# Spread weights of every second chunk: a ScalarE copy and a GpSimd product in place of VectorE's

**Profiler page.** One profiled execution on the slowest core, in us unless ns is written; L12 is line 12 of the kernel. 1 busy time (PEld: TensorE's weight loads), 2 busy tenths in 40 slices (PEclk: granted clock), 3 DMA queues, 4 the chain that ended last, 5 costly groups with the idle time before them and its releaser, 6 DMA issues.

```text
span 1010.1 us, 17584 instructions
## 1 busy us (share of the span) xinstructions
PE 905.1 (90%) x6518; PEld 726.9 (72%) x6518; DVE 749.1 (74%) x2343; ACT 210.6 (21%) x356; POOL 285.4 (28%) x95
## 2 busy tenths in 40 slices
PE   7999999899899958938988988988989989989778
PEld 5657787577789747726877877877877876877667
DVE  2663327634235798998998988998988989989982
ACT  0343213423112312320040040030130230220100
POOL 0123112231210425661441441440521521711600
PEclk9999999999999978978999999999999999999989
DMA  9800110001220400000000000000000000000000
GB/s 350 343 1 7 41 47 0 0 0 47 80 92 1 188 0 2 11 1 22 11 2 22 12 3 22 12 1 23 11 3 22 11 6 17 11 12 12 1 11 12
DMA packets 13954, 37.18 MB, mean 37 GB/s; under 512 B 1840, under 2 KB 10672, under 8 KB 12592
## 3 DMA queue, kind: packets, MB, share of 16 engines
q1 hardware_dynamic: 12864, 35.66, 9.5%
q10 hardware_dynamic: 1008, 0.42, 0.2%
HBM read 28.99 MB, written 7.08 MB: 36 GB/s over the span
## 4 chain that ended last, share of the span: by engine, by line
DVE 41%; PE 37%; issue 15%; POOL 3%; ACT 2%; DMA 0%; POOLq 0%; ACTq 0%; DVEq 0%; SPq 0%
PE ps L715 9%; PE ps L733 6%; DVE top_i L1143 5%; PE ps L876 5%; DVE arena L1220 4%; PE ps L861 4%; DVE arena L1218 4%; DVE arena L1221 3%; PE ps L863 3%; DVE top_v L1136 3%; PE ps L774 3%; DVE pick L1155 3%; DVE arena L1219 2%; DVE arena L1161 2%; DVE arena L1165 2%
## 5 line engine op out<-in xcount | busy, mean ns | idle before, releaser
L876 PE MATMUL ps<-arena 128*128 128x256 f32 x1152 | 274.9, 390 | 5.7 <-DVE arena L1237 4.9
L475 POOL TENSOR_TENSOR exps<-row_exp,exps_in 128x64 f32<-128x64 f32 x18 | 189.8, 10547 | 240.3 <-DVE exps_in L1152 240.3
L876 PEld LDWEIGHTS ps<-arena 128*128 128x128 f32 x1152 | 214.5, 193 | 34.0 <-DVE arena L1231 7.3
L762 PE MATMUL ps<-arena,down_w 128*128 128x256 f16 x1440 | 163.0, 274 | 0.0
L762 PEld LDWEIGHTS ps<-arena,down_w 128*128 128x128 f16 x1440 | 141.7, 98 | 22.9 <-issue 5.1
L861 PE MATMUL ps<-arena 128*128 128x64 f16 x1152 | 93.7, 205 | 69.8 <-DVE arena L1221 60.3
L586 ACT ACTIVATE arena<-ps,act_scale 128x512 f32<-128x512 f32 x120 | 82.4, 687 | 332.8 <-PE ps L762 332.2
L861 PEld LDWEIGHTS ps<-arena 128*128 128x128 f16 x1152 | 84.8, 106 | 89.0 <-issue 47.0
L1231 DVE TENSOR_TENSOR arena<-arena,ps 128x512 f32<-128x512 f32 x144 | 93.6, 685 | 37.5 <-PE ps L863 30.7
L715 PE MATMUL ps<-arena 128*128 128x384 f32 x336 | 111.4, 487 | 4.4 <-ACT arena L540 4.4
L715 PEld LDWEIGHTS ps<-arena 128*128 128x128 f32 x336 | 62.6, 190 | 47.1 <-ACT arena L540 6.8
(11 more groups left out here) (125 smaller groups left out, 1005.5 us busy)
## 6 DMA issues: line engine op xcount, KB each, us to landing
arena<-in_patches SPq DMA_DIRECT2D x4, 1152.0 KB, 13.3
down_w<-in_down SPq DMA_DIRECT2D x1, 4096.0 KB, 31.9
arena<-in_up SPq DMA_DIRECT2D x1, 4096.0 KB, 12.3
arena<-in_patches SPq DMA_DIRECT2D x6, 384.0 KB, 14.9
resid_dram<-arena SPq DMA_DIRECT2D x6, 384.0 KB, 2.6
feat_dram<-arena SPq DMA_DIRECT2D x6, 384.0 KB, 2.8
feat<-feat_dram SPq DMA_DIRECT2D x9, 256.0 KB, 3.3
arena<-resid_dram SPq DMA_DIRECT2D x18, 128.0 KB, 2.1
```

The lines of the kernel that those rows point to most:

```text
L475: pool.tensor_tensor(exps[:, :], row_exp[:, :], exps_in[:, :], ALU.pow).then_inc(s_e, 1)
L762: ins = nc.tensor.matmul(ps[:, q % 2, b * GT:(b + 1) * GT], down_parts[:, 2 * q + b, w, c * EA:(c + 1) * EA], feat_parts[par][:, x, c * GT ...
L876: ins = nc.tensor.matmul(ps[:, 7, r * DIM:(r + 1) * DIM], acts[:, par, b, r * P:(r + 1) * P], up_w[:, b, :], start=(b == 0), stop=(b == EB ...
```

**Timings so far.**

- median of 3 runs: 1011.5 us (1011.43 to 1012.26)
- profiled execution: 1012.0 us, span 1010.1 us
- PE busy: 905.1 us (90%)
- DVE busy: 749.1 us (74%)
- POOL busy: 285.4 us (28%)
- ACT busy: 210.6 us (21%)

**Task.**

```python
h = tok(x, W, b)                            # 2304 tokens x 256
h = h + attn(layernorm(h), ...)             # gated scan and MLP
x = layernorm(h)                            # the expert layer reads this
q = batchnorm(x @ w_q); sim = q . keys      # 8 heads, 2 x 64 keys
scores, experts = top 8 of (top 8 of sim[0]) x (top 8 of sim[1])   # of 4096 experts
a = gelu_new(x . down_embed[experts])
a = softmax(scores) * a                     # a weight for each pick
h = h + sum(a * up_embed[experts])
```

**Change tried.** Chunks 1, 3, 5 and 7 of each tile's spread go to the second PSUM bank as before. ScalarE now copies each of them into one of two SBUF buffers, and GpSimd multiplies the copy into `acts`; VectorE keeps chunks 0, 2, 4 and 6. The two halves of `spread_free` become three semaphores: TensorE waits for VectorE's product (even) or ScalarE's copy (odd) before it overwrites a bank, and for both engines' products before `up`. The new calls stand in the program order of ScalarE and GpSimd as the diff shows.

```diff
@@ -166,6 +166,7 @@
         up_w = carve(EB, DIM)
         feat_parts = [carve(2, DC * GT, dt=F16)]
         res_row = [carve(DIM)]
+        spread_copy = carve(2, 512)
         assert at[0] <= acts_at
         at[0] = acts_at
         acts = carve(2, EB, GT)
@@ -307,7 +308,9 @@
         s_vf = sem("turned_free")
         s_oh = sem("onehots_ready")
         s_g = sem("spread_ready")
-        s_gf = sem("spread_free")
+        s_gf = sem("even_spread_multiplied")
+        s_gc = sem("odd_spread_in_sbuf")
+        s_gp = sem("odd_spread_multiplied")
         s_o = sem("expert_out_ready")
         s_of = sem("expert_out_free")
         s_st = [sem("stored0"), sem("stored1")]
@@ -474,6 +477,17 @@
                 pool.wait_ge(s_ex, T + 1)
                 pool.tensor_tensor(exps[:, :], row_exp[:, :], exps_in[:, :], ALU.pow).then_inc(s_e, 1)
 
+            def products(i, par, r):
+
+                pool.wait_ge(s_a, 16 * i + 16 + 2)
+                for n in range(4):
+                    ch = 2 * n + 1
+                    pool.wait_ge(s_gc, (2 * i + r) * 4 + n + 2)
+                    a = acts[:, par, :, r * P:(r + 1) * P].rearrange("p b (m t) -> p m b t", m=2)[
+                        :, :, :, ch * 8:(ch + 1) * 8]
+                    g = spread_copy[:, n % 2, :].rearrange("p (t m b) -> p m b t", m=2, b=EB)
+                    pool.tensor_tensor(a, a, g, ALU.mult).then_inc(s_gp, 1)
+
             def split_features(i, par):
 
                 pool.wait_ge(s_fhi, i)
@@ -491,6 +505,8 @@
             split_features(1, 1)
             exps_step(0)
             exps_step(1)
+            products(0, 0, 0)
+            products(0, 0, 1)
             with pool.Fori(SPLIT_FIRST, BQ) as q:
                 split_table(q)
             split_features(2, 0)
@@ -498,11 +514,17 @@
             exps_step(3)
             with pool.Fori(1, NBLK - 2, 2) as i:
                 for n in range(2):
+                    products(i + n, 1 - n, 0)
+                    products(i + n, 1 - n, 1)
                     split_features(i + n + 2, 1 - n)
                     exps_step(2 * (i + n) + 2)
                     exps_step(2 * (i + n) + 3)
+            products(NBLK - 2, 1, 0)
+            products(NBLK - 2, 1, 1)
             exps_step(TILES - 2)
             exps_step(TILES - 1)
+            products(NBLK - 1, 0, 0)
+            products(NBLK - 1, 0, 1)
 
 
         @block.scalar
@@ -574,6 +596,13 @@
                         ACT.Copy)
                 ins.then_inc(s_tv, 1)
 
+            def copy_spread(i, r):
+
+                for n in range(4):
+                    act.wait_ge(s_g, (2 * i + r) * 8 + 2 * n + 2)
+                    act.wait_ge(s_gp, (2 * i + r) * 4 + n + 1)
+                    nc.scalar.activation(spread_copy[:, n % 2, :], ps[:, 3, :], ACT.Copy).then_inc(s_gc, 1)
+
             def split_features(i, par, loads):
 
                 act.wait_ge(s_f2[par], loads)
@@ -620,7 +649,9 @@
             gelus(1, 1, SPLIT_FIRST, TURN_FIRST, 1.0 / X_SCALE)
             copy_turned(0)
             gelus(1, 1, TURN_FIRST, BQ, 1.0 / X_SCALE)
+            copy_spread(0, 0)
             copy_turned(1)
+            copy_spread(0, 1)
             with act.Fori(SPLIT_FIRST, BQ) as q:
                 split_table(q)
             split_features(2, 0, 32)
@@ -629,7 +660,9 @@
             gelus(2, 0, TURN_AT, AHEAD, back)
 
             def full_block(i, par, loads):
+                copy_spread(i, 0)
                 copy_turned(2 * i + 1)
+                copy_spread(i, 1)
                 if loads is not None:
                     split_features(i + 2, par, loads)
                 gelus(i + 1, 1 - par, AHEAD, AHEAD + TURN_AT, back)
@@ -642,7 +675,9 @@
                 for n in range(2):
                     full_block(i + n, 1 - n, i * 8 + (24 if n == 0 else 40))
             full_block(NBLK - 2, 1, None)
+            copy_spread(NBLK - 1, 0)
             copy_turned(TILES - 1)
+            copy_spread(NBLK - 1, 1)
 
 
         @block.tensor
@@ -825,7 +860,9 @@
 
             pe.sem_inc(s_simf, 1)
             pe.sem_inc(s_vf, 1)
-            pe.sem_inc(s_gf, 2)
+            pe.sem_inc(s_gf, 1)
+            pe.sem_inc(s_gc, 1)
+            pe.sem_inc(s_gp, 2)
             pe.sem_inc(s_of, 2)
 
             def sim(i, par, tiles):
@@ -854,7 +891,7 @@
                 for ch in range(PAIRS // 8):
                     if ch == 0:
                         pe.wait_ge(s_oh, 2 * i + r + 1)
-                    pe.wait_ge(s_gf, (2 * i + r) * 8 + ch + 1)
+                    pe.wait_ge(s_gc if ch % 2 else s_gf, (2 * i + r) * 4 + ch // 2 + 1)
                     for p in range(8):
                         tt = ch * 8 + p
                         o = ps[:, 2 + ch % 2, p * 2 * EB:(p + 1) * 2 * EB]
@@ -869,7 +906,8 @@
             def up(i, par, r, first, end):
                 if first == 0:
 
-                    pe.wait_ge(s_gf, (2 * i + r) * 8 + 8 + 2)
+                    pe.wait_ge(s_gf, (2 * i + r) * 4 + 4 + 1)
+                    pe.wait_ge(s_gp, (2 * i + r) * 4 + 4 + 2)
 
                     pe.wait_ge(s_of, 2 * i + r + 2)
                 for b in range(first, end):
@@ -1223,11 +1261,11 @@
             def products(i, par, r):
 
                 dve.wait_ge(s_a, 16 * i + 16 + 2)
-                for ch in range(PAIRS // 8):
+                for ch in range(0, PAIRS // 8, 2):
                     dve.wait_ge(s_g, (2 * i + r) * 8 + ch + 1)
                     a = acts[:, par, :, r * P:(r + 1) * P].rearrange("p b (m t) -> p m b t", m=2)[
                         :, :, :, ch * 8:(ch + 1) * 8]
-                    g = ps[:, 2 + ch % 2, :].rearrange("p (t m b) -> p m b t", m=2, b=EB)
+                    g = ps[:, 2, :].rearrange("p (t m b) -> p m b t", m=2, b=EB)
                     V.tensor_tensor(a, a, g, ALU.mult).then_inc(s_gf, 1)
 
             def final(i, r):
```

**Outcome.** Slower: a run takes 0.53% more time than it did.

The changed kernel took 1017.24 us (median of 4 runs, 1014.52 to 1019.09) against 1011.46 us before (1011.3 to 1012.26): a ratio of 1.0053, 95% interval 1.003 to 1.0077, so 3.0 to 7.8 us slower. The profiled execution took 1014.52 us, span 1012.7 us, the shortest of the four.

The account below looks back on a forecast made before the run. The prediction took the once-met opening and the block loop to matter, with VectorE busy nearly all the loop and TensorE having little slack: 1011.5 + 14 (opening) - 6 (loop) + 1 (tail), about 1020.5 us, range 1011 to 1032.

Parts of the forecast that it names:

- The opening, +14 us forecast: Opening of the expert stage, met once: table splitting queued later, +12 us, and GpSimd's first products waiting, +2 us.
- The queue behind the second tile of block 0: Opening: down-table splitting queues behind that tile's copies and products, so VectorE goes on at about 447, not 435.3: +12 us.
- GpSimd free for the splitting: Opening: GpSimd free at about 409.5 us, after VectorE's products of block 0's second tile end at 409.4.
- GpSimd's first products: Opening: they wait for an earlier exponential, holding back the first up and turn_picks: +2 us.
- The products were estimated at 1.3 us: Each GpSimd product: 1.3 us, twice the 0.68 us of 256 elements.
- The loop, -6 us forecast: Loop over blocks: shorter second tile and less contention in hots, about -0.9 us a block, -6 us over seven blocks.
- GpSimd's feature split: Loop: it leaves hots, giving up to 0.9 us a block, of which about 0.5 returns as contention elsewhere.
- The halved products: Loop: VectorE loses four of eight 0.69 us products a tile; only about 0.6 us of each block's second tile leaves the path.
- TensorE's later `up`: Loop: up starts about 1.3 us later, inside the 2.11 us that TensorE waits.
- The tail, +1 us forecast: Tail: the up there stands behind the last GpSimd product, adding about 1 us.
- The sum: Whole kernel: 1011.5 + 14 - 6 + 1, about 1020.5 us; slower given 0.85.
- The way to not slower: Loop: hots contention vanishes, both tiles shorten, 2 us a block repays the opening, about 1011 us; faster 0.09, same 0.06.

Follow-up runs that it names:

- the 991.05 us execution: Profiled execution of the changed kernel with all products of the first and last block on VectorE, blocks 1 to 7 shared; median 994.38 us.

**Why the prediction was right, and which of its sums were not.**

**The main cause.** The kernel became 5.8 us slower because the new copies and products of block 0 stand ahead of the table splitting in the program order of ScalarE and GpSimd, and the exponentials that VectorE needs stand behind that splitting. With block 0 alone put back on VectorE the kernel took 995.07 us, 22 us less than the changed kernel's 1017.24 and 1.7% less than the kernel before; 17.5 us of this are the opening's in the two traces. The loop itself became faster by more than was forecast, and paid most of the opening back.

**The opening, +14 us forecast: right in kind, too small.** Between the first and the third building of one-hot rows the trace lost 17.75 us. The queue behind the second tile of block 0 was put at 12 us and took 13.9; it took 12.9 with that tile alone shared. VectorE's wait for the exponentials grew from 1.98 to 14.72 us. The prediction had GpSimd free for the splitting when VectorE's products of that tile end; it was free 2.4 us later, at 413.01 against 410.62 us. GpSimd's first products, waiting for an earlier exponential and holding back the first `up`, were put at 2 us and took 3.9 (3.8 with the first tile alone shared). The products were estimated at 1.3 us and took 1.53. TensorE's granted clock also fell behind the wait, which the sum had no term for: over 385 to 412 us it was 0.90 against 0.99 before.

**The loop, -6 us forecast: the term that was mis-sized.** It gave back 14.5 us over the 13 tiles that follow, about 2.2 us a block and not 0.9. Two steps of that sum were too small.
- GpSimd's feature split, a 128x512 subtraction once a block, no longer stands beside `hots`, VectorE's building of one-hot rows. This was counted at 0.9 us a block with 0.5 returning elsewhere. Nothing returned: VectorE's sum of pairs, which had slowed from 0.69 to 1.20 us beside GpSimd in the opening, stayed at 0.69 in every block of the loop. The kernel before with only this split delayed took 1001.5 us, 9 us less. Of the 10.7 us that its loop saved in the trace, 5.8 are the 0.96 us that one VectorE product had been slowed by in each of six blocks, 3.4 go with fewer tiles lengthened by TensorE's half clock (three in place of six), and 1.5 are open. With block 0 on VectorE, putting the split back beside `hots` raised the time from 995.1 to 1004.7 us, and the loop's part in the trace by 5.8, with four such tiles in both.
- The halved products were counted at 0.6 us for the second tile and next to nothing for the first. At full clock the making and multiplying of a tile's eight chunks (its spread) shortened from 5.74 to 5.03 us. Between the two kernels with the split late, the stretch from the second tile's `hots` to the next then lost 0.7 us (49.99 to 49.30), and that from the first tile's 0.21 (19.58 to 19.37), where the next building of one-hot rows waits behind TensorE's last chunk.

Of the 14.5 us then about 5.8 are the feature split, 6 the products (0.92 us in six and a half blocks), and about 1 the clock (6 spreads lengthened at 1.2 GHz became 4). Some 1.5 us are not assigned.

**That TensorE's later `up` would be absorbed: right.** The prediction had the `up` start about 1.3 us later, inside a wait of TensorE. It waited 19.6 us in all for GpSimd's products, and its waits for one-hot rows fell from 60.3 to 41.9. With the last product of each first tile put back on VectorE these waits were gone, and the loop took 473.4 us as against 473.3.

**The tail, +1 us forecast: right in kind.** It took 1.6 us more from the last building of one-hot rows to the end, and 1.6 less again with the last block on VectorE.

**The sum.** +14 - 6 + 1 made +9; in the profiled execution it was +17.75 - 14.46 + 2.0, from a first `hots` that was 2.65 us early, and over the runs +5.8 us. Both large terms were too small, and their errors offset each other: that the total came so near is in part luck. With the loop as it was and the opening as forecast the sum would have been about 1012 us. The forecast of slower rested on the opening's term, which was sound. The way to not slower that it named (both tiles shorten, contention does not return, 2 us a block) is what the loop did; it fell short of the opening, which had grown as well.

**What to carry to other kernels.**

Before work is moved to an idle engine, read what already stands in that engine's queue behind the new instructions, and who waits for it: an engine that is idle for 72% of the span was on the path once, and that one place took back the gain of the whole loop. Use such a change only in the stretch where it pays; here the loop alone shared, with block 0 left as it was, turned 5.8 us slower into 16.7 faster. When two engines' neighbouring instructions both run long in one tile and short in another, try a wait that keeps them apart before anything is moved: one wait gave 9 us here, with 5.8 us of the trace's gain in the slowed product itself.

**What the runs showed of the hardware that was not expected.**

- VectorE's product of two operands in SBUF (128x4096, 16-bit) took 2.29 us alone and 3.25 beside GpSimd's feature split, which took 1.16 alone and 2.1 to 3.0 beside it. VectorE's products with one operand in PSUM took 687 ns beside GpSimd's and 685 without. The Trainium skill, "GPSIMD Engine Reference", section "1. Specifications", says that the two engines share an SBUF interface, and that VectorE's instructions contend for it when they have two SBUF inputs or run in a two-port mode; these traces agree.
- TensorE's clock fell to 1.2 GHz for part of a spread behind waits that seem short. In the kernel before, 12 spreads of the loop stood behind waits of 2.1 to 2.7 us. In the 7 us from their start the mean granted clock was 0.76 to 0.78 at eight of them and 1.00 at four, and six of the eight lost 1.0 to 1.3 us. Behind waits of up to 1.26 us it was 1.00 at every spread in these traces. Which of the waits of over 2 us it follows changes from execution to execution: with the loop shared and no zeros added, four of them in most, one in the 991.05 us execution. Filling the waits with products of zeros gave 10 us at 54 and 6 of them, and cost 11 us at 96 and 14.
- A product of zeros, 128x128 by 128 columns in f32, took 0.225 us, while three transposes of the same shape had taken 0.34 us together. The trace has two records for each product of zeros (192 for 96) and one for each transpose, some 0.11 us a record. An estimate across two kinds of use was off by a factor of two.
